# Two chained 3x3 convolutions: the first in fp32 on sixteen 32x32 tiles, the second in bf16 on 32x32 tiles, x in a ring of 20 chunks

## Chip, cores and metric

The kernel runs on one core of a Trainium2 chip. The metric is the device time of one execution, in microseconds (us); lower is better. The other seven cores of the chip do nothing.

## What is computed

x holds 16 images of 16 channels and 512 x 512 pixels in fp32. Two layers follow each other, and each adds its result to its input.

```python
# layer 0: group norm, a kernel mixed per image out of three, 3x3 with reflected edges
x = x + _L0_conv_ref(_gn(x), w_experts, bias, fc_w, fc_b)
#   pooled  = mean over the image;  routing = softmax(pooled @ fc_w.T + fc_b)
#   kernels = einsum('bn,noihw->boihw', routing, w_experts)
# layer 1: group norm, quantised to integers by ONE maximum over all images, 3x3 with zero edges
x = x + _L1_conv_ref(_gn(x), weight_int8, scale_weight, bias)
#   scale_input = max(abs(x)) / 128
#   x_q = round(clip(x / scale_input, -127, 127));  acc = conv(x_q, weight_int8)
#   out = acc * (scale_input * scale_weight) + bias
```

Group norm (8 groups of two channels, so a group's mean and variance over the whole image) must be known before the first convolution of an image can begin. The maximum over all images must be known before the second layer can begin at all. So the program has two stages with a full stop between them: stage one reads x, makes the first convolution and writes the result y to `mid` in memory; stage two reads `mid`, quantises, makes the second convolution, adds and writes the output.

## The kernel before

An image is cut into 16 chunks (KC) of 128 partitions x 2048 fp32 (1 MiB each; 256 chunks in all, N). A partition holds one channel of one of eight places (four rows times two column parities), so that a 3x3 filter becomes a matmul with 128 input partitions and 128 output partitions, plus matmuls with 64 input partitions for what lies over the edge of such a block. `xs` holds the 16 chunks of one image.

**Stage one.** Per chunk:

- SyncE issues every DMA: `load_x` for the next image, and `store` for y. A load waits until VectorE has read the chunk for the last time (`low_done`).
- VectorE makes four `bn_stats` (L760) on each chunk of the next image as it lands, the low half of x (`low`, L894) and two maxima of squares (`greatest`, L901). Between two images it works out the norm, the routing and the weights (L769 to L879).
- The fp32 product is made of fp16 halves: x * rstd is split into a high half (`high`, ScalarE, L424) and a low half (`low`, VectorE), and the weights into `w16` and `w16low`. The convolution is the sum of three products: w16 x high, w16 x low, w16low x high.
- GpSimd copies the edge rows and mends the edge columns (`pads`, L332 to L347), since the reflected edges must be in the tile.
- TensorE (`conv`): per half chunk, `inner` makes 12 matmuls of 128 x 128 with 512 columns (L551), and `outer` 12 matmuls of 64 x 128 (L567), two of which run side by side on the two halves of the array. `half_done` tells ScalarE.
- ScalarE (`evacuate`) reads each half chunk out of PSUM twice: with the bias into y and with a sum (L444), and squared with a sum (L448).

PSUM (8 banks, `acc`) holds two chunks.

**Between the stages** the maxima of all chunks are drawn together (L1045 to L1075), and 40 matmuls (L686) are made on data nobody needs while the first chunks are quantised.

**Stage two.** Per chunk ScalarE scales (L524), VectorE clips and rounds in two operations (L1085, L1087, `integers`) and adds the result to x in two halves (L1100), TensorE (`conv1`) makes 12 matmuls of 128 x 128 and 24 of 64 x 128 in bf16 (L699, L704), and SyncE loads seven chunks ahead (AHEAD1) and stores. The last image of stage one stays in `xs` (its y is never written to `mid`), so stage two begins with it and needs no load for its first 16 chunks.

Each engine runs its own program in the order in which it is written; the semaphores named above are all that orders them.

## Time and profile before

| | us |
|---|---|
| median of 3 runs | 3608.26 (3606.49 to 3608.66) |
| the profiled execution's own time | 3608.01 |
| its span, first to last instruction | 3606.2 |
| TensorE / VectorE / ScalarE / GpSimd busy | 3509.9 / 3268.5 / 2189.7 / 638.9 |

The profile is of one execution on the chip. A group's busy time is the time in which at least one of its instructions ran, so instructions that overlap count once; "mean ns" is the duration of one. A matmul's duration holds the fill and drain of the array, which overlap with its neighbours', so it is longer than the distance between two of them. "PEclk" is the clock that was granted to TensorE in tenths of 2.4 GHz. "PEld" is TensorE's load of weights. Of an fp32 matmul the trace holds two records.

### The profile page before, as it was taken

To read this page: it belongs to the slowest core of one execution; us is meant where nothing else is said; L and a number is where in the kernel's file an instruction comes from. 1 tells how busy PE (TensorE), PEld (TensorE's weight loads), DVE (VectorE), ACT (ScalarE), POOL (GpSimd) and SP (SyncE) were. 2 spreads that over 40 slices of the span, in tenths; PEclk is the share of its full clock that TensorE was granted. 3 is DMA by queue.
4 is the path that set the end of the run, shared out by engine and by line. 5 is a ranking of instruction groups with operands and counts; after the bars stand their busy time and mean duration, and the time that the engine had idled before them with its cause. 6 is when DMAs were issued, how large, how long until landed. Compare 5 with 4: busy or idle time off the path is not lost.

```text
span 3606.2 us, 66157 instructions
## 1 busy us (share of the span) xinstructions
PE 3509.9 (97%) x22310; PEld 1515.7 (42%) x22310; DVE 3268.5 (91%) x3484; ACT 2189.7 (61%) x2609; POOL 638.9 (18%) x1526
## 2 busy tenths in 40 slices
PE   4999999999999999999999998999999999999999
PEld 1444444444444444444444443444444444444444
DVE  8999999999999999999999966888888888988988
ACT  2777777787787787777787784333333333333332
POOL 1233233233233233223233230000000000000000
PEclk7999999999999999999999999999999999999999
DMA  6766766666676676676676501899999999999998
GB/s 269 269 243 244 270 241 248 261 251 249 252 256 247 242 268 255 234 275 247 236 273 251 222 0 59 334 387 387 388 387 388 388 390 388 388 390 386 389 391 331
DMA packets 144874, 1043.35 MB, mean 289 GB/s; under 512 B 16464, under 2 KB 17488, under 8 KB 17744
## 3 DMA queue, kind: packets, MB, share of 16 engines
q1 hardware_dynamic: 144848, 1043.01, 76.4%
q8 instruction: 15, 0.25, 0.0%
q14 instruction: 11, 0.09, 0.0%
HBM read 522.33 MB, written 520.09 MB: 289 GB/s over the span
## 4 chain that ended last, share of the span: by engine, by line
PE 85%; DVE 5%; issue 4%; ACT 2%; POOL 2%; DMA 1%; DVEq 0%; ACTq 0%; POOLq 0%; SPq 0%
PE acc L699 37%; PE acc L551 31%; PE acc L567 15%; DVE w L810 1%; PE acc L704 1%; ACT hl L424 1%; ACT squared L448 1%; DMA xs<-in_x 1%; DVE maxs L901 1%; DVE bn L760 1%; POOL w L364 1%; ACT y L444 1%; DVE w16both L818 0%; DVE route L807 0%; PE acc L686 0%
## 5 line engine op out<-in xcount | busy, mean ns | idle before, releaser
L551 PE MATMUL acc<-hl,w16both 128*128 128x512 f16 x6144 | 1387.2, 380 | 12.3 <-ACT squared L448 12.3
L699 PE MATMUL acc<-hl,w 64*128 64x512 bf16 (+1 forms) x8832 | 1371.5, 377 | 0.0
L524 ACT ACTIVATE y<-xs,q_bias,q_scale 128x2048 f32 x256 | 536.5, 2096 | 845.4 <-DMA xs<-mid 751.7
L551 PEld LDWEIGHTS acc<-hl,w16both 128*128 128x128 f16 x6144 | 575.0, 97 | 794.9 <-issue 106.1
L699 PEld LDWEIGHTS acc<-hl,w 64*128 64x128 bf16 (+1 forms) x8832 | 585.8, 94 | 733.5 <-issue 194.8
L1100 DVE SCALAR_TENSOR_TENSOR xs<-acc,out_scale,xs 128x1024 f32 (+1 forms) x512 | 655.6, 1281 | 143.9 <-PE acc L699 143.9
L444 ACT ACTIVATE y<-acc,y_bias 128x1024 f32<-128x1024 f32 x480 | 533.2, 1111 | 411.8 <-PE acc L551 303.6
L901 DVE TENSOR_REDUCE maxs<-squared 128x1 f32<-128x1024 f32 x512 | 617.2, 1220 | 125.3 <-ACT squared L448 116.7
L567 PE MATMUL acc<-hl,w16both 64*128 64x512 f16 x6144 | 716.5, 377 | 13.4 <-ACT squared L448 13.4
L760 DVE BATCH_NORM_STATS2 bn<-xs 128x6 f32<-128x512 f32 (+1 forms) x1024 | 629.0, 687 | 4.0 <-DMA xs<-in_x 3.9
L894 DVE SCALAR_TENSOR_TENSOR hl<-xs,rstd,hl 128x2048 f16<-128x2048 f32 x256 | 601.6, 2350 | 13.4 <-ACT hl L424 8.1
L448 ACT ACTIVATE squared<-acc,sq_bias 128x1024 f32<-128x1024 f32 x512 | 567.9, 1109 | 21.8 <-DVE maxs L901 21.8
L424 ACT ACTIVATE hl<-xs,rstd 128x2048 f16<-128x2048 f32 (+1 forms) x256 | 511.2, 1997 | 0.4
L332 POOL TENSOR_TENSOR hl<-hl,ones 64x514 f16<-64x514 f16 x240 | 258.4, 1077 | 1229.1 <-DVE hl L894 1226.9
L567 PEld LDWEIGHTS acc<-hl,w16both 64*128 64x128 f16 x6144 | 273.1, 94 | 425.6 <-issue 103.3
L1087 DVE TENSOR_SCALAR hl<-y 128x2048 bf16<-128x2048 f32 x256 | 314.8, 1230 | 8.7
L1085 DVE TENSOR_SCALAR y<-y 128x2048 f32<-128x2048 f32 x256 | 311.8, 1218 | 2.3 <-ACT y L524 2.3
L704 PE MATMUL acc<-hl,w 64*128 64x256 bf16 (+1 forms) x672 | 135.4, 270 | 0.0
L448 ACT ACTIVATION_READ_ACCUMULATOR squared<-acc,sq_bias (+1 forms) x512 | 104.2, 203 | 0.0
L342 POOL TENSOR_TENSOR right_pads<-hl,is_right 128x32 f16<-128x32 f16 (+1 forms) x256 | 96.7, 378 | 1.3
L444 ACT ACTIVATION_READ_ACCUMULATOR y<-acc,y_bias x480 | 94.7, 197 | 0.0
L347 POOL TENSOR_TENSOR hl<-right_pads,left_pads 128x32 f16<-128x32 f16 (+1 forms) x256 | 82.5, 322 | 20.0
(129 smaller groups left out, 750.6 us busy)
## 6 DMA issues: line engine op xcount, KB each, us to landing
xs<-in_x SPq DMA_DIRECT2D x256, 1024.0 KB, 6.3
out<-xs SPq DMA_DIRECT2D x256, 1024.0 KB, 6.8
mid<-y SPq DMA_DIRECT2D x240, 1024.0 KB, 4.5
xs<-mid SPq DMA_DIRECT2D x240, 1024.0 KB, 9.1
we<-in_w_experts SPq DMA_DIRECT2D x1, 1152.0 KB, 12.0
cst<-in_consts SPq DMA_DIRECT2D x1, 640.0 KB, 4.1
hl<-hl SPq DMA_DIRECT2D x16, 32.1 KB, 4.0
w<-in_w_int SPq DMA_DIRECT2D x1, 384.0 KB, 3.0
```

The source lines that it names most:

```text
L424: nc.scalar.activation(hl[:, 0, slot(u, 0):slot(u, NB), 0:HB], patches(xs[:, k, :]), ACT.Copy, scale=rstd[:]).then_inc(high_done, 1)
L444: nc.scalar.activation(to, made, ACT.Identity, bias=y_bias[:], accum_out=sums[:, bass.ds(2 * n + h, 1)])
L448: nc.scalar.activation(squared[:, at], made, ACT.Square, bias=sq_bias[:], accum_out=squares[:, bass.ds(2 * n + h, 1)]).then_inc(y_done, 1)
L524: nc.scalar.activation(y[:, u % 2, :], xs[:, j * RING + u, :], ACT.Identity, scale=q_scale[:, bass.ds(b, 1)], bias=q_bias[:, bass.ds(b, 1) ...
L551: last = nc.tensor.matmul(acc[:, bank * W:(bank + 1) * W], w_[:, (2 * odd + t) * P:(2 * odd + t + 1) * P], hl[:, part, first:first + 2, t: ...
L567: made.append(nc.tensor.matmul(acc[:, bank * W:(bank + 1) * W], w_[rows, (4 + t) * P:(5 + t) * P], hl[rows, part, blocks_, t:t + HB], star ...
L699: return nc.tensor.matmul(acc[:, bank * W:(bank + 1) * W], w8[rows, weights * P:(weights + 1) * P], q16[rows, slots[0]:slots[1] + 1:step, ...
L760: last = nc.vector.bn_stats(bn[:, bass.ds(c * Q + q, 1), :].rearrange("p a s -> p (a s)"), xs[:, c, q * W:(q + 1) * W])
L894: nc.vector.scalar_tensor_tensor(out=hl[:, 1, at, 0:HB], in0=patches(xs[:, k, :]), scalar=rstd[:], in1=hl[:, 0, at, 0:HB], op0=ALU.mult, o ...
L901: nc.vector.tensor_reduce(out=maxs[:, bass.ds(2 * k + h, 1)], in_=squared[:, h * HALF:(h + 1) * HALF], axis=AX, op=ALU.max).then_inc(range ...
L1087: nc.vector.tensor_scalar(q16[:, slot(u, 0):slot(u, NB), 1:HB + 1], patches(y[:, u % 2, :]), ROUND - QMAX, ROUND, ALU.max, ALU.subtract).t ...
L1100: nc.vector.scalar_tensor_tensor(out=kept, in0=made, scalar=out_scale[:], in1=kept, op0=ALU.mult, op1=ALU.add).then_inc(out_done, 1)
```

## The change

**Layout.** A partition now holds a channel of one row of a row pair (32 partitions: two rows of 16 channels), and four such groups of 32 partitions lie above each other. A chunk is still a sixteenth of an image, but each row is 514 wide: the reflected columns come with x from memory. Four rows with the reflected edges come in a small array of their own, `ends`.

```diff
-R = P // C
-Q = 4
-KC = H // (R * Q)
+T = 32
+G = 4
+KC = H // (2 * G * G)
-CW = Q * W
+CW = G * W
+WP = W + 2
+SPARE = 4
+SLOTS = KC + SPARE
-HB = W // 2
-NB = 2 * Q
-SLOTS = NB + 1
-WP = HB + 2
-HALF = 2 * W
...
-        xs = sb("xs", [P, KC, CW], f32)
-        hl = sb("hl", [P, 2, RING * SLOTS, WP], f16)
-        q16 = hl[:, 0, :, :].bitcast(bf16)
-        w32 = sb("w32", [P, WCOLS], f32)
-        w16both = sb("w16both", [P, 2 * WCOLS], f16)
+        xs = sb("xs", [P, SLOTS, G * WP])
+        ends_x = sb("ends_x", [T, 2, 2, WP])
+        q16 = xs[:, SLOTS - 2:, :].rearrange("p s w -> p (s w)").bitcast(bf16).rearrange("p (u w) -> p u w", u=RING * G)
+        w32 = sb("w32", [P, 2, TAPS])
+        w8 = sb("w8", [P, TAPS1], bf16)
```

**SyncE.** x lies in 20 places instead of 16; the last four chunks of an image alternate between two sets of places. A load waits for the convolution of the chunk it replaces. All 16 images now go through `mid`, and the first image is loaded back while the last is convolved.

```diff
+        def chunk_of(i):
+            return (i + KC - LEAD) % KC
+        def slot_of(c, odd):
+            return c + SPARE if c >= KC - LEAD and odd else c
+        def rows_of(c, odd):
+            return xs[:, slot_of(c, odd), :].rearrange("p (a w) -> p a w", a=G)
...
+                def load_x(b, i, odd):
+                    sp.wait_ge(x_in[i % RING], 16 * (b * (KC // RING) + (i // RING + 1)))
+                    sp.sem_inc(load_turn, 1)
+                    c = chunk_of(i)
+                    sp.dma_start(xs[:, slot_of(c, odd), :], x[b, c]).then_inc(x_in[i % RING], 16)
...
+                def image(b, odd, left):
+                    for k in range(KC):
+                        n = b * KC + k
+                        if left > 1 or (left == 1 and k < KC - LEAD):
+                            sp.wait_ge(conv_done, 16 * n + 16)
+                            if k < KC - LEAD:
+                                load_x(b + 1, k + LEAD, 1 - odd)
+                            else:
+                                load_x(b + 2, k - (KC - LEAD), odd)
+                                if k == KC - 1:
+                                    load_ends(b + 2, odd)
+                        elif left == 0:
+                            if k < 2:
+                                sp.wait_ge(mid_out[k], 16 * (KC // 2 + 1))
+                            sp.wait_ge(conv_done, 16 * n + 16)
+                            sp.dma_start(xs[:, k, 0:CW], mid[k]).then_inc(first_in, 16)
+                        sp.wait_ge(y_done, n + (1 + AHEAD))
+                        sp.dma_start(mid[n], y[:, k % 2, :]).then_inc(mid_out[k % 2], 16)
```

**TensorE, first convolution.** No halves: fp32 x against fp32 weights, `w32`, with rstd and the identity (for "x +") in the weights. Each chunk has 48 matmuls `tops` (input rows -1 and 0 of an output pair) and 48 `bottoms` (rows 1 and 2), each 32 x 32 with 512 columns. Sixteen matmuls in a row go to sixteen different tiles of the array: four groups of input partitions times four of output partitions. `bottoms` waits for all of `tops` of its chunk, since both add into the same places of PSUM from different tiles. The waits for the next image's means and weights stand at chunks 14, 15, 0 and 1.

```diff
+                def quadrant(i):
+                    return slice(i * T, (i + 1) * T)
+                def settled():
+                    pe.sem_inc(tile_turn, 1)
+                def tops(k, odd):
+                    for dx in range(3):
+                        for a in range(G):
+                            for r in range(G):
+                                if k == 0 and a == 0 and r == 0:
+                                    rows = ends_x[:, odd, 0, :]
+                                else:
+                                    rows = rows_of(k, odd)[quadrant(r), a, :]
+                                at = (k % 2 * G + r) * W
+                                made = nc.tensor.matmul(acc[quadrant((a + r) % G), at:at + W], w32[quadrant(r), odd, dx * T:(dx + 1) * T],
+                                                        rows[:, dx:dx + W], start=(dx == 0), stop=False)
+                                if dx == 2:
+                                    made.then_inc(tops_done, 1)
+                def bottoms(k, odd):
+                    for dx in range(3):
+                        for a in range(G):
+                            for r in range(G):
+                                bank = (r - 1) % G
+                                if r > 0:
+                                    rows = rows_of(k, odd)[quadrant(r), a, :]
+                                elif a < G - 1:
+                                    rows = rows_of(k, odd)[quadrant(r), a + 1, :]
+                                elif k < KC - 1:
...
+                                made = nc.tensor.matmul(acc[quadrant((a + bank) % G), at:at + W],
+                                                        w32[quadrant(r), odd, (3 + dx) * T:(4 + dx) * T],
+                                                        rows[:, dx:dx + W], start=False, stop=(dx == 2))
+                                if dx == 2:
+                                    made.then_inc(conv_done, 1)
...
+                        pe.wait_ge(y_done, n + (AHEAD - 1))
+                        settled()
+                        tops(k, odd)
+                        if k == 0 or (k >= KC - 2 and left > 0):
+                            pe.wait_ge(y_done, n + AHEAD)
+                        if k == 0:
+                            centres(b)
+                        if k == KC - 2 and left > 0:
+                            group_means(b + 1)
+                        if k == KC - 1 and left > 0:
+                            mean_sums(b + 1, 1 - odd)
+                        pe.wait_ge(tops_done, 16 * n + 16)
+                        settled()
+                        bottoms(k, odd)
```

**ScalarE, VectorE, GpSimd, first stage.** `high`, `low`, `pads` and the split of the weights are gone. ScalarE reads PSUM once per chunk and squares y from its own copy. VectorE keeps the four statistics and one maximum. GpSimd subtracts the edge columns of each chunk, for the mean of y.

```diff
+                def differences(b, i, odd):
+                    pool.wait_ge(bn_done, b * KC + (i + 1))
+                    rows = rows_of(chunk_of(i), odd)
+                    nc.gpsimd.tensor_tensor(diff[:, odd, i * G:(i + 1) * G, :], rows[:, :, 0:2], rows[:, :, W:W + 2],
+                                            ALU.subtract).then_inc(diff_done, 1)
...
+                def evacuate(b, k, odd):
+                    n = b * KC + k
+                    act.wait_ge(mid_out[k % 2], 16 * (b * (KC // 2) + (k // 2 + 1)))
+                    act.wait_ge(conv_done, 16 * n + 16)
+                    nc.scalar.activation(y[:, k % 2, :], acc[:, k % 2 * CW:(k % 2 + 1) * CW], ACT.Identity,
+                                         bias=y_bias[:, odd:odd + 1]).then_inc(y_done, 1)
+                    act.wait_ge(y_done, n + (1 + AHEAD))
+                    act.wait_ge(range_done, n + (AHEAD - 1))
+                    nc.scalar.activation(squared[:, k % 2, :], y[:, k % 2, :], ACT.Square, bias=minus_mean[:, bass.ds(b, 1)],
+                                         accum_out=squares[:, bass.ds(n, 1)]).then_inc(square_done, 1)
...
+                def greatest(n, k):
+                    dve.wait_ge(square_done, n + 1)
+                    nc.vector.tensor_reduce(out=maxs[:, bass.ds(n, 1)], in_=squared[:, k % 2, :], axis=AX, op=ALU.max).then_inc(range_done, 1)
...
+                    n = b * KC
+                    for k in range(KC - LEAD):
+                        greatest(n + k, k)
+                        if left > 0:
+                            if k == KC - LEAD - 1:
+                                base = image_base(b + 1)
+                                early_means(b + 1, 1 - odd, base)
+                            statistics(b + 1, k + LEAD, 1 - odd)
+                    if left == 0:
```

**TensorE, second convolution.** 144 matmuls of 32 x 32 with 512 columns per chunk, in four phases of 36. In a phase twelve of the sixteen tiles are in use, with three matmuls each; a phase waits for the twelve tiles of the one before.

```diff
+                    def cell(r, bank, phase, tap, col, place, chunk, ends_phase):
+                        begins, finishes = opens(bank, col, phase)
+                        at = (half + bank) * W
+                        for_rows = no_row[quadrant(r), :] if chunk is None else q16[quadrant(r), chunk % RING * G + place, :]
+                        made = nc.tensor.matmul(acc[quadrant(col), at:at + W], w8[quadrant(r), tap * T:(tap + 1) * T],
+                                                for_rows[:, tap % 3:tap % 3 + W], start=(begins and tap % 3 == 0),
+                                                stop=(finishes and tap % 3 == 2))
+                        if ends_phase:
+                            made.then_inc(phase_done, 1)
+                    for phase in range(G):
+                        if phase > 0:
+                            pe.wait_ge(phase_done, 12 * G * n + 12 * phase)
+                            settled()
+                        for dx in range(3):
+                            for r in range(G):
+                                bank = (r + phase) % G
+                                far = (r + 2) % G
+                                cell(r, bank, phase, dx, r, bank, u, dx == 2)
+                                if bank > 0:
+                                    cell(r, bank, phase, 3 + dx, (r + 1) % G, bank - 1, u, dx == 2)
+                                else:
+                                    cell(r, bank, phase, 3 + dx, far, G - 1, u if far > 0 else None if first else u - 1, dx == 2)
+                                if bank < G - 1:
+                                    cell(r, bank, phase, 6 + dx, (r - 1) % G, bank + 1, u, dx == 2)
+                                else:
+                                    below = u if (far - bank) % G < G - 1 else None if last else u + 1
+                                    cell(r, bank, phase, 6 + dx, far, 0, below, dx == 2)
```

The matmuls at the start of the program (`warm`) and the 40 between the stages are gone. The second stage of VectorE, ScalarE and SyncE is as before, but for the place of the integers (`q16` lies in the last two places of `xs`) and that VectorE waits once per chunk for TensorE, not once per half.

What the engines' programs hold, row by row: first TensorE in stage one, one chunk before (L551 `inner`, L567 `outer`):

```order
L583 REGISTER_ALU
L587 REGISTER_ALU [waits pads_done]
L551 MATMUL acc<-hl,w16both 128x512 [waits y_done]
L551 MATMUL acc<-hl,w16both 128x512 x11
L567 MATMUL acc<-hl,w16both 128x512 x12
L587 ISA
L567 MATMUL acc<-hl,w16both 128x512 [waits y_done]
L567 MATMUL acc<-hl,w16both 128x512 x11
L551 MATMUL acc<-hl,w16both 128x512 x12
```

The same engine and place now (L425 `tops`, L445 `bottoms`):

```order
L484 REGISTER_ALU
L425 MATMUL acc<-xs,w 32x512 [waits y_done]
L425 MATMUL acc<-xs,w 32x512 x47
L495 ISA
L445 MATMUL acc<-xs,w 32x512 [waits tops_done]
L445 MATMUL acc<-xs,w 32x512 x47
```

48 matmuls with four starts become 96 with two waits: one on ScalarE (`y_done`) and one, `tops_done`, on TensorE's own matmuls.

VectorE in stage one, one chunk before (`maxs` are the maxima, `hl` the halves, `bn` the statistics):

```order
L900 ISA
L901 TENSOR_REDUCE maxs<-squared 128x1 [waits y_done]
L900 REGISTER_ALU
L901 TENSOR_REDUCE maxs<-squared 128x1 [waits y_done]
L760 BN_STATS bn<-xs 128x6 [waits x_in2]
L760 BN_STATS bn<-xs 128x6 x3
L892 REGISTER_ALU
L894 SCALAR_TENSOR_TENSOR hl<-xs,rstd,hl 128x8x256 [waits high_done]
```

and now:

```order
L654 REGISTER_ALU
L655 ISA [waits square_done]
L655 TENSOR_REDUCE maxs<-squared 128x1
L581 BN_STATS bn<-xs 128x6 [waits x_in2]
L581 BN_STATS bn<-xs 128x6 x3
```

The low half is gone, and one maximum over the whole chunk stands for two over halves.

TensorE in stage two, one chunk before:

```order
L724 REGISTER_ALU [waits out_done]
L699 MATMUL acc<-hl,w 128x512 [waits q16_done]
L699 MATMUL acc<-hl,w 128x512 x23
L733 ISA
L699 MATMUL acc<-hl,w 128x512 [waits edge_done]
L699 MATMUL acc<-hl,w 128x512 x5
L733 REGISTER_ALU
L699 MATMUL acc<-hl,w 128x512 [waits edge_done]
L699 MATMUL acc<-hl,w 128x512 x5
```

and now (`xs` is where the integers lie):

```order
L525 REGISTER_ALU [waits out_done]
L532 MATMUL acc<-xs,w 32x512 [waits q16_done]
L532 MATMUL acc<-xs,w 32x512 x35
L541 ISA
L532 MATMUL acc<-xs,w 32x512 [waits phase_done]
L532 MATMUL acc<-xs,w 32x512 x35
L541 REGISTER_ALU
L532 MATMUL acc<-xs,w 32x512 [waits phase_done]
L532 MATMUL acc<-xs,w 32x512 x35
L541 REGISTER_ALU
L532 MATMUL acc<-xs,w 32x512 [waits phase_done]
L532 MATMUL acc<-xs,w 32x512 x35
```

36 matmuls with two waits on its own work become 144 with three.

## Rows read from the trace of the kernel before

**Rows 1.** Page, parts 1, 2, 4: busy time, clock, DMA load, chain.

```profile
PE 3509.9 (97%) x22310; PEld 1515.7 (42%) x22310; DVE 3268.5 (91%) x3484; ACT 2189.7 (61%) x2609; POOL 638.9 (18%) x1526
...
PEclk7999999999999999999999999999999999999999
...
DMA  6766766666676676676676501899999999999998
...
PE 85%; DVE 5%; issue 4%; ACT 2%; POOL 2%; DMA 1%; DVEq 0%; ACTq 0%; POOLq 0%; SPq 0%
```

**Rows 2.** Windows; stretch, busy us of PE, PEld, DVE, ACT, POOL (instructions), clock, DMA share, GB/s.

```profile
60.00:74.00 14.00, 7.00 (x23) 4.18 (x24) 12.80 (x17) 2.19 (x3) 5.77 (x12) 0.50 0.37 130
74.00:2192.00 2118.00, 2089.93 (x12564) 884.96 (x12563) 1961.38 (x2314) 1642.30 (x2341) 621.81 (x1495) 1.00 0.64 237
2208.00:3606.00 1398.00, 1391.80 (x9541) 617.83 (x9539) 1238.87 (x1025) 536.54 (x256) 0.00 (x0) 1.00 0.96 372
2400.00:3500.00 1100.00, 1100.00 (x7564) 488.09 (x7559) 985.35 (x815) 427.60 (x204) 0.00 (x0) 1.00 1.00 388
```

**Rows 3.** Chain in order of time, first conv; start us, us, what.

```profile
1463.32 5.33 PE acc L551 x24
1468.65 2.71 PE acc L567 x22
1471.36 5.32 PE acc L551 x24
```

**Rows 4.** Page, part 5: costliest groups; busy us, mean ns, idle before.

```profile
L1100 DVE SCALAR_TENSOR_TENSOR xs<-acc,out_scale,xs 128x1024 f32 (+1 forms) x512 | 655.6, 1281 | 143.9 <-PE acc L699 143.9
...
L901 DVE TENSOR_REDUCE maxs<-squared 128x1 f32<-128x1024 f32 x512 | 617.2, 1220 | 125.3 <-ACT squared L448 116.7
...
L448 ACT ACTIVATE squared<-acc,sq_bias 128x1024 f32<-128x1024 f32 x512 | 567.9, 1109 | 21.8 <-DVE maxs L901 21.8
...
L424 ACT ACTIVATE hl<-xs,rstd 128x2048 f16<-128x2048 f32 (+1 forms) x256 | 511.2, 1997 | 0.4
...
L1087 DVE TENSOR_SCALAR hl<-y 128x2048 bf16<-128x2048 f32 x256 | 314.8, 1230 | 8.7
```

**Rows 5.** Timeline, first conv: four statistics, a column-sum read.

```profile
1504.79 2.47 DVE L760 BATCH_NORM_STATS2 bn<-xs 128x6 f32<-128x512 f32 x4
...
1508.44 0.20 ACT L448 ACTIVATION_READ_ACCUMULATOR squared<-acc,sq_bias  x1
```

**Rows 6.** Groups by form, TensorE, start-up and sums; records, busy us, mean ns.

```profile
L631 PE MATMUL acc<-cst 64*64 64x512 f32 x32 | 3.7, 595 | 0.0
...
L631 PE MATMUL acc<-cst 64*32 64x512 f32 x32 | 1.9, 595 | 0.0
...
L631 PE MATMUL acc<-w 32*32 32x512 bf16 x32 | 0.7, 379 | 0.0
...
L618 PE MATMUL acc<-sums_of_x,w 128*128 128x2 f32 x192 | 24.8, 257 | 13.5 <-DVEq L813 13.3
```

**Rows 7.** Timeline, VectorE, second conv before the first load.

```profile
2227.69 1.28 DVE L1100 SCALAR_TENSOR_TENSOR xs<-acc,out_scale,xs 128x1024 f32 x1 [0.56 <-PE acc L699]
...
2233.12 1.28 DVE L1100 SCALAR_TENSOR_TENSOR xs<-acc,out_scale,xs 128x1024 f32 x1 [0.56 <-PE acc L699]
```

**Rows 8.** Timeline: first conv's first and last matmuls, second conv's start.

```profile
69.55 1.01 PE L551 MATMUL acc<-hl,w16both 128*128 128x512 f16 x2
...
2193.02 1.48 PE L567 MATMUL acc<-hl,w16both 64*128 64x512 f16 x12
...
2208.28 2.09 ACT L524 ACTIVATE y<-xs,q_bias,q_scale 128x2048 f32 x1 [11.42 <-DVEq L1080]
```

**Rows 9.** DMA queues, 200 to 2080 us, then 2080 to 2320: code packets.

```profile
q8 instruction: 1, 0.02, 0.0%
...
q8 instruction: 8, 0.13, 0.2%
```

**Rows 10.** Waits, 2400 to 3500 us.

```profile
ACT y L524 <- DMA xs<-mid: 655.3, 198, 4.0
```

1141 lines of the change are left out of this document (407 added, 734 removed).

## The prediction

> **What bounds the kernel now.** Read the page's busy shares and the chain of waits first [rows 1]: TensorE is busy 97% of the span and carries 85% of the chain, at the full clock in all but the first of the 40 slices. The DMA line of the same rows cuts the run in two: about 6 to 7 tenths in the first half, 9 or more in the second. The table of windows [rows 2] gives the stages: the first convolution with TensorE at 2090 of 2118 us and the DMA at 237 GB/s, then the second at 388 GB/s and a DMA share of 1.00.
>
> In stage one the chain in order of time repeats 24 matmuls of L551 and 24 of L567 [rows 3]: from 1463.32 to 1471.36 is 8.04 us for a chunk. 512 columns at 2.4 GHz take 0.213 us; 24 turns of L551 and 12 of L567 (two side by side) are 36 x 0.213 = 7.68, so 0.36 us is left for the four block starts of a chunk, 0.09 each. The other engines have less to do per chunk: VectorE four statistics (2.47 [rows 5]), two maxima of 1.22 and the low half of 2.35 (busy 1961 of 2118 us [rows 2]), 7.3 us; ScalarE four passes of 1.1, one of 2.0 and four sum reads of 0.20 [rows 4, 5], 7.2 us; the DMA 2.10 MB, which at 388 GB/s is 5.4 us. The first convolution is TensorE's, 8.04 us a chunk.
>
> Stage two has three limits within 0.5 us. A chunk takes 2233.12 - 2227.69 = 5.43 us already in the first image, where nothing is loaded [rows 7]: that is TensorE, on which VectorE waits 0.56 us. Later the DMA has to move 2.097 MB, 5.40 us at 388 GB/s, and ScalarE waits for loads for 655 us [rows 10]. VectorE needs 2 x 1.28 (L1100) and two operations of 1.23 (L1087 and its like before it), 5.0 us [rows 4].
>
> **The change part by part.** The times of before [rows 8]: 69.6 us until the first matmul of the convolution, 2124.9 until the last one ends (2194.5), 13.8 until the second stage's first work at 2208.3, and 1398 to the end. 3606.2 is the span; 1.8 lies around it (3608.0 for the profiled execution, the median of the runs is 0.25 above).
>
> *First convolution, TensorE.* Before shows no fp32 matmul on 32 x 32 tiles, but two neighbours [rows 6]. The start-up made 16 fp32 matmuls (32 records, two each) on 64 x 64 tiles in 3.7 us: four tiles at a time are 8 turns, and (3.7 - 0.595) / 7 = 0.44 us a turn. 16 more on 64 x 32 tiles, eight at a time, took 1.9: (1.9 - 0.595) / 3 = 0.435. Twice the tiles, the same turn. And 32 bf16 matmuls on 32 x 32 tiles took 0.7 us, one duration of 0.379 and one more turn: 16 tiles do run together. So 96 fp32 matmuls, 192 records, 16 at a time: 12 turns x 0.435 = 5.2 us. Bounds: 12 x 0.427 = 5.1 (1024 cycles at 2.4 GHz) below; above, the 32 x 32 row read at its worst, (0.7 - 0.379) / 0.213 = 1.5 times the ideal turn, 7.8.
>
> The new wait: `bottoms` begins when all 16 last `tops` have ended, and behind it on TensorE stands everything else, the next chunk's `tops` too. The array empties: a record lasts 0.595 and a turn 0.435, so at least 0.16 us is exposed, plus the signals of 16 matmuls and a first weight load. No row shows TensorE waiting for itself. Below: 0. Above: one whole record and a load, 0.7. I take 0.45, nearer the record, since 16 signals come together. With 0.1 for the start of a chunk (the 0.09 above): 5.2 + 0.45 + 0.1 = **5.75 us a chunk**, 5.5 to 6.1 by the likely bounds.
>
> The Trainium skill, TensorE: Matmul & The Clock Gate (The cost: per-tile semaphore tail), gives 25 + 4.7 per tile + 26.3 ns per signal, 521 ns for 16 tiles and 16 signals. By that the chunk would be 5.82 and the total 18 us more. No row here shows such a tail.
>
> *What lies beside it.* DMA: 128 x 8224 B read and 1.049 MB written, 2.10 MB, 5.4 us at 388 GB/s (5.4 to 5.6 if the odd row length costs something). VectorE: 2.47 + a maximum over 2048 of at most 2 x 1.22 = 4.9. ScalarE: two passes of 2048 at 2.0 to 2.1 [rows 4] and one sum read, 4.4. All are below 5.75, the DMA by only 0.3: removing the halves frees 2.35 of VectorE and 2.0 of ScalarE, which is worth nothing by itself but is what lets 5.75 stand, since 7.2 would not. 256 x 5.75 = 1472, against 256 x 8.04 = 2058: **586 less**.
>
> *Between images.* 2124.9 - 2058 = 67 us now, 4.4 for each of 15 boundaries. The chain there (norm, routing, weights) shrinks: 3 weight operations over 192 columns in place of 768, no split, no first rows, all in fp32. But the last chunk's load waits for the convolution of chunk 11, statistics follow, and TensorE now waits at chunks 14, 15, 0 and 1. Following the program I find about 3 us a boundary, 45 to 48 in all: **19 less**; 0 to 60 by bounds.
>
> *Start.* The 16 loads and statistics stay. The preparation shrinks by about 8 us; without `warm` the first chunk runs at half clock either way (0.50 from 60 to 74 us [rows 2]), a little longer in fp32, +3: **5 less**.
>
> *Between the stages.* ScalarE's and VectorE's last passes are over whole chunks (+3), the correction of means is shorter (-1): **2 more**.
>
> *Second convolution.* 144 matmuls in four phases of 12 tiles with three each: 12 turns x 0.22 = 2.6 us, plus four drains. Each of 0.25 to 0.7: 3.6 to 5.4, I take 4.6. That is below VectorE (5.0) and the DMA (5.4). TensorE, which set 5.43, goes, and the DMA at 5.40 is late next; VectorE's wait for whole chunks is covered by the two halves of PSUM. The first 16 chunks fall to 5.1 (-5), the other 240 stay at 5.40 to 5.45 with more code to fetch, and the first chunks run at half clock without L686: **0 to 2 more**. The image that stayed on the chip now goes through `mid`: 16 more stores and 16 loads, all inside stage one's time per chunk, where the last image has no x to load.
>
> Sum: -586 - 19 - 5 + 2 + 2 = -606; 3608.0 - 606 = **3002 us**.
>
> **The rivals.**
>
> *The array does not carry 16 fp32 streams.* The start-up matmuls of a row group all read the same x; now four tiles of a group read different rows. If a turn is 1.5 times as long, the chunk takes 7.8 + 0.55 = 8.35, 256 x 2.6 = +666 on my sum: 3668, slower than before. It decides from 8.1 us a chunk (5.75 + 606/256), a turn of 0.63 us. For it: no row shows distinct streams. Against it: the turn did not move from four tiles to eight. At 7 us a chunk it would be 3320. The Trainium skill, same page (Measured speedup vs the span model), gives 10.6 times for 16 tiles, not 16, which would be this 1.5; but it measures one turn with its drain, and rows 6 show a second turn for less than 0.379.
>
> *TensorE falls to 1.2 GHz in stage two.* It would stream 2.6 of 5.4 us there, with four drains a chunk; before it never paused. A phase is then 3 x 0.427 + 0.5 = 1.78, a chunk 7.1: 256 x 1.67 = +428, 3430. Against it: at 1.2 GHz it would be busy nearly all the time, and rows 2 show the clock coming back under such work (0.50 until 74 us, 1.00 after). Part of the time would be 3100 to 3300.
>
> *Code is fetched late.* The loop of stage one now holds two images of 16 written-out chunks with 96 matmuls each. Before, the loops ran from 200 to 2080 us with one packet of code, and 8 came where straight code began [rows 9]; the new loop is some ten times as long. If each chunk waits 1 us for code: +256, 3258.
>
> *DMA-bound.* If TensorE's wait is nothing, the DMA sets 5.45: -77, 2925.
>
> **How the numbers follow.** The forecast, with the DMA-bound case, 0.66 (2890 to 3130); too few streams 0.12, of which 0.06 above 8.1; low clock 0.12; code 0.10. The likeliest is 3002. The range 2890 to 3310 holds the first case nearly whole, the code case and the milder half of the clock case, 0.8. What this kernel's runs tell from no change is about 0.2%. Slower: 0.06 for the streams and 0.02 for two cases together, 0.08; same 0.02; faster 0.90.
>
> **What would show it.** A chunk of stage one from one first L425 to the next: 5.75 us; a gap of 0.3 to 0.6 between the last L425 and first L445; ScalarE waiting for TensorE, VectorE near 85% busy, DMA share above 0.9. In stage two DMA 388 GB/s and share 1.00, TensorE pausing, clock 1.00. Wrong if L425's turns are longer than 0.45 us, if PEclk drops below 9 in stage two, if packets of code run through stage one and TensorE stops beside them, or if TensorE waits more than 5 us at chunk 0 of an image.

## The result: 4352 us, slower by a fifth

The changed kernel takes 4351.7 us (4343.2 to 4377.3 in 4 runs), the kernel before 3608.1 beside it: 1.207 times as long, 95% interval 1.202 to 1.212. 3002 was predicted, 2890 to 3310 the range. The forecast was wrong in sign and by 1350 us. A run over 1.5% longer than the fastest of its kernel counts as slow and is left out of such ratios; that concerns one run below.

The profile after, as its page has it (lines of parts 1 to 4 and the largest group of 5):

```profile
PE 3154.5 (73%) x86342; PEld 1536.1 (35%) x86342; DVE 2566.3 (59%) x2775; ACT 1580.4 (36%) x1057; POOL 133.5 (3%) x438
...
PEclk9999999999999999999997777787677777777777
DMA  7666666666666666676663676877567787767766
...
q8 instruction: 655, 10.73, 1.0%
...
issue 54%; PE 38%; DVE 5%; POOL 3%; DMA 1%; DVEq 0%; POOLq 0%; ACT 0%; SPq 0%; ACTq 0%
...
L532 PE MATMUL acc<-xs,w 32*32 32x512 bf16 x36768 | 1193.3, 474 | 829.7 <-issue 435.0
```

Against [rows 1] four things moved together: TensorE's busy share fell from 97% to 73% and no other engine's rose; the chain, 85% TensorE before, is now 54% "issue", time in which TensorE waited for nothing that the profile shows; the clock is at 0.6 to 0.8 through stage two; and the instruction queue, which brings the engines their code, moved 655 packets of 16 KB (256 instructions each) where the kernel before moved 15, one of them in the 1880 us of [rows 9]. By stage:

```profile
74.00:2301.00 2227.00, 1945.60 (x49164) 1002.27 (x49164) 1269.47 (x1626) 1039.77 (x797) 119.15 (x403) 0.99 0.67 243
2313.00:4341.00 2028.00, 1193.30 (x36864) 524.47 (x36864) 1237.99 (x1024) 535.89 (x256) 0.00 (x0) 0.75 0.69 259
```

(Windows, columns as in [rows 2].) Stage one: 2236 us from the first convolution's start at 65, 8.73 a chunk, where 5.75 was forecast. Stage two: 2028 us, 7.92 a chunk, where 5.43 was. The timeline of ScalarE's copies out of PSUM, one a chunk (start us, us, what, idle before and for whom), shows what kind of loss it is in stage one:

```profile
2239.54 1.97 ACT L356 ACTIVATE y<-acc,y_bias 128x2048 f32<-128x2048 f32 x1 [5.39 <-PE acc L445]
2246.61 1.97 ACT L356 ACTIVATE y<-acc,y_bias 128x2048 f32<-128x2048 f32 x1 [2.98 <-PE acc L445]
2256.96 1.97 ACT L356 ACTIVATE y<-acc,y_bias 128x2048 f32<-128x2048 f32 x1 [6.25 <-PE acc L445]
2264.03 1.97 ACT L356 ACTIVATE y<-acc,y_bias 128x2048 f32<-128x2048 f32 x1 [2.98 <-PE acc L445]
```

7.07, 10.35, 7.07: two losses on top of each other. An undisturbed chunk takes 7.07 us in this last image (6.96 to 7.0 in most of the others), not 5.75, and between such chunks stand others with 2 to 4 us more. In stage two, what the engines wait for from 2500 to 4300 us (us in total, times, longest):

```profile
PEld acc L532 <- issue: 1273.3, 1329, 8.2
...
DVE xs L778 <- PE acc L532: 694.9, 208, 15.7
...
ACT y L392 <- DMA xs<-mid: 59.0, 15, 4.5
```

TensorE's weight loads wait for their own issue, up to 8.2 us at once; the waits for loads of `mid`, 655 us in [rows 10], are down to 59.

### The profile page after: what moved, and what is told of

Read it like the earlier page. It is cut to its first block, busy times and chain, and to the rows that moved or that the text cites. A ratio compares the mean times of both kernels' runs of the same rounds, so it can differ in the third digit from the quotient of the medians.

```text
span 4341.4 us, 189249 instructions
## 1 busy us (share of the span) xinstructions
PE 3154.5 (73%) x86342; PEld 1536.1 (35%) x86342; DVE 2566.3 (59%) x2775; ACT 1580.4 (36%) x1057; POOL 133.5 (3%) x438
## 4 chain that ended last, share of the span: by engine, by line
issue 54%; PE 38%; DVE 5%; POOL 3%; DMA 1%; DVEq 0%; POOLq 0%; ACT 0%; SPq 0%; ACTq 0%
PE acc L532 29%; PE acc L425 4%; PE acc L445 4%; DVE xs L778 2%; DVE y L763 2%; POOL rstd L290 1%; POOL diff L285 1%; DMA xs<-in_x 1%; DVE bn L581 1%; DVE xs L765 0%; POOLq L283 0%; DVEq L784 0%; POOL masked L304 0%; DVEq L778 0%; DVE w L635 0%
## 5 line engine op out<-in xcount | busy, mean ns | idle before, releaser
L532 PE MATMUL acc<-xs,w 32*32 32x512 bf16 x36768 | 1193.3, 474 | 829.7 <-issue 435.0
L425 PE MATMUL acc<-xs,w 32*32 32x512 f32 x24480 | 1091.6, 608 | 95.4 <-issue 94.9
L445 PE MATMUL acc<-xs,w 32*32 32x512 f32 x24480 | 975.4, 601 | 156.7 <-issue 102.6
L532 PEld LDWEIGHTS acc<-xs,w 32*32 32x32 bf16 x36768 | 524.5, 96 | 1498.3 <-issue 1427.2
L655 DVE TENSOR_REDUCE maxs<-squared 128x2048 f32 (+1 forms) x256 | 584.6, 2284 | 736.2 <-ACT squared L361 731.3
L356 ACT ACTIVATE y<-acc,y_bias 128x2048 f32<-128x2048 f32 x256 | 503.4, 1966 | 1092.0 <-PE acc L445 1092.0
L425 PEld LDWEIGHTS acc<-xs,w 32*32 32x32 f32 x24480 | 592.6, 104 | 440.1 <-issue 287.4
L581 DVE BATCH_NORM_STATS2 bn<-xs 128x6 f32<-128x512 f32 x1024 | 629.8, 679 | 34.0 <-DMA xs<-in_x 30.5
L445 PEld LDWEIGHTS acc<-xs,w 32*32 32x32 f32 x24480 | 388.6, 103 | 700.2 <-issue 622.1
L361 ACT ACTIVATE squared<-y,minus_mean 128x2048 f32<-128x2048 f32 x256 | 512.6, 2002 | 31.7 <-ACT y L356 6.0
L765 DVE TENSOR_SCALAR xs<-y 128x2048 bf16<-128x2048 f32 x256 | 314.7, 1229 | 8.7
L425 PE MATMUL acc<-ends_x,w 32*32 32x512 f32 x96 | 60.8, 752 | 23.8 <-issue 16.7
L445 PE MATMUL acc<-ends_x,w 32*32 32x512 f32 x96 | 49.9, 599 | 0.0
```

Source lines behind the costliest of these rows:

```text
L356: nc.scalar.activation(y[:, k % 2, :], acc[:, k % 2 * CW:(k % 2 + 1) * CW], ACT.Identity, bias=y_bias[:, odd:odd + 1]).then_inc(y_done, 1)
L361: nc.scalar.activation(squared[:, k % 2, :], y[:, k % 2, :], ACT.Square, bias=minus_mean[:, bass.ds(b, 1)], accum_out=squares[:, bass.ds(n ...
L425: made = nc.tensor.matmul(acc[quadrant((a + r) % G), at:at + W], w32[quadrant(r), odd, dx * T:(dx + 1) * T], rows[:, dx:dx + W], start=(dx ...
L445: made = nc.tensor.matmul(acc[quadrant((a + bank) % G), at:at + W], w32[quadrant(r), odd, (3 + dx) * T:(4 + dx) * T], rows[:, dx:dx + W], ...
L532: made = nc.tensor.matmul(acc[quadrant(col), at:at + W], w8[quadrant(r), tap * T:(tap + 1) * T], for_rows[:, tap % 3:tap % 3 + W], start=( ...
L581: last = nc.vector.bn_stats(bn[:, odd, i * G + a, :], rows[:, a, 1:W + 1])
```

## The experiments

Three things had to be told apart: what an undisturbed chunk is made of (the rate of instructions, the array, the waits); whether the written-out code makes the rest; and whether the low clock of stage two is a cause of its own.

### TensorE by itself

`m1_rates` runs nothing but matmuls, in loops or written out, with a wait between stretches. A pair is one load of weights and one multiplication; an fp32 matmul is two pairs, so it makes two passes through its tile. A turn is one matmul, or one pass, on each of the tiles in use.

> The kernel computes nothing of the reference: it loads one chunk of x and lets TensorE run fourteen stretches of matmuls, each in a loop or written out, with a wait between them. Theory A (TensorE's instruction rate bounds): after the first full burst every load-and-multiply pair of a 32x32 tile takes some 37 ns, whatever it reads: fp32 (two pairs each) 1.18 us per turn of 16 tiles, bf16 0.59 us, the same where all tiles read the same columns, and the same with 128 columns in place of 512; fp32 and bf16 on 64x64 tiles keep the array's rate, 0.22 us per pass of 4 tiles (0.87 for fp32 if it takes four passes). Rival B (the array or the read ports can't carry 16 fp32 streams): fp32 is over 0.59 us per pass while bf16 is at 0.22 to 0.3, tiles with shared columns are faster, and 128 columns take about a quarter of 512. Theory C (code is fetched in blocks and stalls): the written-out stretches of the same matmuls show pauses of 1 to 3 us about every 128 pairs, the loops none; rival D (the pauses of the changed kernel come from waits or DMA alone): written out and looped take the same time. One in sixteen semaphores or sixteen in sixteen: same time by A, longer by over 5 ns each if the counting costs. The loop of 432 matmuls (864 instructions) shows whether a body of that size still runs without pauses: A and C say yes, as the loops of the kernel before did with some 1200.

Windows inside seven of the stretches (columns as in [rows 2], without ACT); the pace is the length over PE's count:

```profile
11.00:83.00 72.00, 72.00 (x2265) 52.70 (x2260) 0.00 (x0) 0.00 (x0) 1.00 0.00 0
85.00:158.00 73.00, 73.00 (x2304) 55.33 (x2293) 0.00 (x0) 0.00 (x0) 1.00 0.00 0
160.00:231.00 71.00, 71.00 (x2274) 49.65 (x2243) 0.00 (x0) 0.00 (x0) 1.00 0.02 4
234.00:258.00 24.00, 24.00 (x1611) 19.47 (x1585) 0.00 (x0) 0.00 (x0) 1.00 0.00 1
260.00:306.00 46.00, 25.30 (x1646) 20.15 (x1620) 0.00 (x0) 0.00 (x0) 1.00 0.02 4
308.00:389.00 81.00, 81.00 (x762) 34.32 (x756) 0.00 (x0) 0.00 (x0) 1.00 0.00 0
600.00:658.00 58.00, 58.00 (x1719) 55.00 (x1720) 0.00 (x0) 0.00 (x0) 1.00 0.00 1
```

In order: fp32 on 32x32 tiles, 31.8 ns a pair; the same with all tiles reading the same columns, 31.7; the same written out, 31.2; bf16, 14.9; bf16 written out, 27.9; fp32 on 64x64 tiles, 106.3, a quarter of which is 26.6; bf16 with every matmul counted, 33.7. So theory A falls: instructions can follow at 15 ns a pair and less (12.7 with 128 columns, at a clock of 0.83). What is left of it is that sixteen narrow fp32 tiles take 0.51 us for a turn of one pass each, 1.2 times the 0.43 of wide ones, whatever they read.

The code theory held in one half: written-out bf16 stops every 128 pairs, the timeline shows it,

```profile
262.33 1.99 PE L47 MATMUL acc<-b 32*32 32x512 bf16 x128 [0.96 <-issue]
...
266.07 1.99 PE L47 MATMUL acc<-b 32*32 32x512 bf16 x128 [1.74 <-issue]
```

one block of 256 instructions per 3.5 to 3.7 us, but written-out fp32, which uses a block in 128 x 31.2 ns = 4.0 us, did not stop at all. Blocks come ahead of their use, and in these stretches TensorE stops only where it is through a block before the next is there.

`m2_rates` adds the kernel's pattern of counts and waits, longer loops, and transfers beside. (A count is a matmul's increment of a semaphore.)

> Computes nothing of the reference: fourteen stretches of matmuls, the last five beside 1 MB transfers. The first rates kernel showed 32 ns per load-and-multiply pair for fp32 on 32x32 tiles (26.6 is the rate on 64x64), 15 for bf16, 34 where every bf16 matmul counts a semaphore, and 16 KB of written-out code every 3.5 us. Theory A2: 7.0 us a chunk is 192 pairs x 32 ns = 6.1 plus the price of 32 counted matmuls and two waits. Then (3), 3 turns, the third counted and waited for, takes 3.5 us, and (4), one count, under 3.35; if a count costs fp32 nothing, (2) stays at 32 ns and (3) and (4) are alike. (1), another order of tiles: 32 ns if the limit is per instruction, over 2 ns apart if tiles are in each other's way. (5), a phase of the second convolution: 1.33 us; (6), one count: 1.33 if the drain is the price, under 1.15 if the twelve counts are. (7) and (8), loops of 1536 and 2048 instructions: 15 ns where the body stays in the code store, 27 where not. (9), fp32 64x32 tiles: 53 ns at the array's rate, 64 if narrow tiles cost the same surplus. (10), beside transfers, looped: 32 ns. (11), written out beside transfers both ways: pauses of 1 to 3 us, 37 to 45 ns per pair, where alone it showed none (31.3); rival: transfers don't touch the code's path, 32 ns. (12), bf16: 16 KB every 6 to 7 us, 50 ns per pair. (13) and (14), one transfer at a time: between.

The windows lie in stretches (3) to (12), one line each, in order:

```profile
161.00:258.00 97.00, 80.45 (x2287) 35.08 (x2300) 0.00 (x0) 0.00 (x0) 1.00 0.00 0
261.00:350.00 89.00, 80.14 (x2290) 34.89 (x2272) 0.00 (x0) 0.00 (x0) 1.00 0.00 0
352.00:420.00 68.00, 40.40 (x1704) 21.02 (x1716) 0.00 (x0) 0.00 (x0) 1.00 0.00 0
422.00:477.00 55.00, 40.24 (x1692) 20.86 (x1692) 0.00 (x0) 0.00 (x0) 1.00 0.00 0
480.00:541.00 61.00, 52.59 (x3747) 48.41 (x3728) 0.00 (x0) 0.00 (x0) 1.00 0.01 2
543.00:710.00 167.00, 98.24 (x5062) 68.94 (x5037) 0.00 (x0) 0.00 (x0) 0.82 0.02 5
711.00:772.00 61.00, 60.81 (x1145) 33.79 (x1137) 0.00 (x0) 0.00 (x0) 1.00 0.00 0
775.00:852.00 77.00, 74.35 (x2274) 54.77 (x2249) 0.00 (x0) 0.00 (x0) 0.98 0.71 219
854.00:952.00 98.00, 80.52 (x2274) 44.40 (x2274) 0.00 (x0) 0.00 (x0) 0.97 0.65 211
955.00:1018.00 63.00, 34.36 (x1618) 24.32 (x1595) 0.00 (x0) 0.00 (x0) 0.81 0.64 210
```

(3) Three fp32 turns (six of one pass) and a wait for 16 counts: 97 / 2287 x 96 = 4.07 us, against 3.05 for the passes, so the wait costs 1.0; (4) with one count 3.73. (5) and (6), a phase of the second convolution: 1.44 us with twelve counts, 1.17 with one. Counts at a drain cost 0.34 us for 15 of them, 0.27 for 11, 23 to 25 ns each. The Trainium skill, TensorE: Matmul & The Clock Gate (The cost: per-tile semaphore tail), says that the increments of tiles serialize, 26.3 ns each, and these runs agree to 4 ns.

(7), a loop of 1536 instructions, keeps 16.3 ns a pair; (8), 2048, takes 33.0: its body is fetched anew each time round (47 packets in the 167 us), and the clock reads 0.82 beside those stops.

Then the part that the kernel lives in: written-out fp32 beside transfers (11) takes 43.1 ns where it took 31.2 alone, while the loop beside the same transfers (10) takes 33.9. One transfer at a time (13, 14) gave 36.4 and 35.8, the latter for bf16 in place of 38.9 (12). A block lasts 128 pairs, so beside the transfers one came every 5.5 us in (11) and every 5.0 in (12), against 3.6 alone. A block of code is late when the DMA is busy.

The Trainium skill, Runtime: NRT & Kernel Launch (Instruction fetch mechanics), has TensorE's store as 128 KiB, 2048 instructions, refilled in blocks of 16 KiB, and the cost of crossing a block as mostly hidden. The block and the size agree with (7), (8) and the 128 pairs. Hidden the cost was for written-out fp32 with the DMA idle (31.2 ns a pair, against 31.8 looped), but not for bf16 (27.9 against 14.9), nor for fp32 beside transfers (43.1 against 33.9); there the measurement decides.

### Undo the written-out code, stage by stage

> The changed kernel with the second convolution's TensorE code as one loop over four chunks (1152 instructions) in place of a loop over the twelve chunks' worth that stood in its body; the missing rows at an image's top and bottom are therefore taken from the neighbouring chunk and not left out. Nothing else differs. Theory (code fetch stalls TensorE and the stalls drop its clock): the instruction queue shows about 280 packets fewer, the granted clock of stage two is back to 0.95 or more, a chunk takes 5.3 to 5.6 us in place of 7.93, and the whole 3,710 to 3,790 us. Rival 1 (the four waits per chunk for TensorE's own matmuls, or the light use of the array, drop the clock whatever the code does): packets go, the clock stays at 0.75 to 0.8, a chunk takes 7 to 7.5 us, the whole 4,110 to 4,240. Rival 2 (the time is in the instruction rate or the array alone): no change, 4,330 to 4,370.

In the changed kernel this code is a loop over images whose body holds twelve chunks' worth, 12 x 288 = 3456 instructions, more than the 2048 of (8):

```
-                with pe.Fori(0, B) as b:
-                    for u in range(RING):
-                        conv1(b, 0, u, u == 0, False)
-                    with pe.Fori(1, KC // RING - 1) as j:
...
+                with pe.Fori(0, N // RING) as j:
+                    for u in range(RING):
+                        conv1(0, j, u, False, False)
```

3704.6 us (1.027 of before, 1.026 to 1.029): the theory, rivals 1 and 2 out. 647 us went with a loop statement. This run takes a wrong row at an image's edges; `second_loop_rows` is the same with the edges computed, so it computes the whole reference:

```
+                    nc.scalar.activation(no_row[part_, :], q16[part_, chunk * G + place, :], ACT.Identity,
+                                         scale=inside[part_, bass.ds(j, 1)]).then_inc(rows_done, 1)
```

> The changed kernel with the second convolution's code in one loop over four chunks (1152 instructions and some waits), now with the rows beyond an image's edges as zeros: ScalarE makes, once per four chunks each, the two 32-partition rows that may be zero (a multiplication by 0 or 1), and TensorE waits for them. The reference is computed in full. Theory (the code's fetching was stage two's whole loss): stage two takes 5.37 to 5.45 us a chunk, as in the looped experiment whose edges were wrong, the clock is at 0.95 or more, the whole 3,700 to 3,720. Rival (the two waits more per four chunks, or the 128 copies on ScalarE, are on the path): over 5.55 a chunk, 3,750 or more.

3706.1 us (1.028, 1.026 to 1.030). Its windows, inside stage two and over all of it:

```profile
2500.00:3500.00 1000.00, 642.27 (x26952) 333.63 (x26932) 905.13 (x749) 455.49 (x281) 0.00 (x0) 1.00 1.01 392
2313.00:3698.00 1385.00, 883.41 (x36864) 460.26 (x36864) 1238.07 (x1024) 623.18 (x385) 0.00 (x0) 0.99 0.96 376
```

1385 us, 5.41 a chunk, DMA share 1.01, clock 1.00: what the prediction had for this stage. The same 36864 matmuls with the same four waits a chunk ran at a clock of 0.75 with the long body. So the low clock isn't from the waits or the lightly used array; it goes where the stops for code go. It does not come with every such stop, though. The written-out bf16 stretch of `m1_rates` stops for 1.0 to 2.0 us at each block and reads 1.00; (8) and (12) of `m2_rates` also have stops of 3.3 to 4.8 us and read 0.82 and 0.81; and in stage two of the changed kernel TensorE stands still for up to 7.3 us (its timeline):

```profile
3196.90 1.46 PE L532 MATMUL acc<-xs,w 32*32 32x512 bf16 x27 [7.27 <-issue]
```

Stage one, with stops mostly of 2 us or less, reads 0.99. How the 643 us between 2028 and 1385 divide into the stops themselves and the slower passes behind them is not told apart: the loop took both away. The pace of the blocks alone doesn't give them, as the queue moved only 225 packets in the 1800 us from 2500, one in 8.0 us.

For stage one the same can't be done with x as it lies: its slots repeat only after 32 chunks. So both runs multiply constants, and the looped one repeats two chunks:

```
-                                    rows = rows_of(k, odd)[quadrant(r), a, :]
+                                rows = we[:].rearrange("p e t -> p (e t)")[quadrant(r), 16 * a:16 * a + WP]
...
+                            with pe.Fori(1, KC // 2 - 1) as j:
+                                middle(b, j, 0)
+                                middle(b, j, 1)
```

> The changed kernel with the first convolution's matmuls multiplying constants (the experts' weights as rows, the identity's taps as weights), 192 load-and-multiply pairs a chunk as before, so that twelve of the sixteen chunks of an image can run in a loop over two chunks (768 instructions). All waits, copies, statistics and transfers stay; the values computed are others. Theory (code fetch): the looped chunks take 7.06 us each with no pauses, the four written-out ones of an image 8.7 to 9; stage one 256 x 7.06 + 64 x 1.7 = some 1,920 us in place of 2,237, the whole some 4,030. Rival (pauses come from waits for other engines or DMA): stage one stays at 2,200 to 2,240. Rival (the array can't carry sixteen different streams of real rows): a looped chunk differs from 7.06 by more than 0.3 us.

> The control of the looped one: the same constants as rows and weights, the code written out as in the changed kernel. By the code theory it takes what the changed kernel takes, 8.7 us a chunk in stage one and some 4,350 us in all, with chunks of 7.06 where no block of code falls in; if the values or the place of the rows mattered, it would be apart from that by more than 1%.

The control took 4299.7 us, 1.2% less than the changed kernel and so just past the 1% that was set as the mark; a second, slow run took 4372.6. But its chunks alternate as the changed kernel's do, and stage one, where alone it differs, ends at the same place: the last copy out of PSUM starts at 2302.0 in the profiled execution (the second run), at 2295.9 in the changed kernel. So the data and the place of the rows make no difference that shows. The looped one took 4101 (1.137; 1.130 to 1.144), and stage two begins at 2084.4 in place of 2312.8: 228 us less with 12 of 16 chunks looped. A looped chunk on TensorE and on ScalarE:

```profile
1115.09 3.77 PE L422 MATMUL acc<-we,cst 32*32 32x512 f32 x96
1119.01 3.40 PE L435 MATMUL acc<-we,cst 32*32 32x512 f32 x96 [0.15 <-PE acc L422]
1122.07 2.49 PE L422 MATMUL acc<-we,cst 32*32 32x512 f32 x59
```

```profile
1108.80 1.97 ACT L356 ACTIVATE y<-acc,y_bias 128x2048 f32<-128x2048 f32 x1 [6.22 <-PE acc L435]
1115.78 1.97 ACT L356 ACTIVATE y<-acc,y_bias 128x2048 f32<-128x2048 f32 x1 [2.79 <-PE acc L435]
1122.76 1.97 ACT L356 ACTIVATE y<-acc,y_bias 128x2048 f32<-128x2048 f32 x1 [2.79 <-PE acc L435]
```

6.98 us each, ten in a row. `bottoms` (L435) to the next `tops` is 3.06 us, six turns of a pass at 0.51; `tops` to `bottoms` is 3.92, the same plus 0.86 for the wait. That 317 us were expected and 228 came has a place too: the four chunks at an image's edge, still written out, took up to 15.8 us where the code of the next image begins. At one such place, at 315 us, TensorE stands 4.61 us for its own issue and then works at a clock of 0.50, at 0.85 us a pass in place of 0.51.

The last experiment on this writes out the code of the kernel before:

```
-                with pe.Fori(0, B - 1) as b:
+                for b in range(B - 1):
```

(and so for the other two loops over chunks and the one over images in stage two)

> The kernel before with all of TensorE's loops over chunks and images written out (some 22,000 load-and-multiply pairs, 2.8 MB of code); nothing else differs. It issues some 96 instructions a chunk in stage one and 74 in stage two, so a block of 256 instructions lasts 21 and 19 us, against 3.5 to 7 us that a block takes to come. Theory (a block is fetched ahead while the one before it runs, and TensorE stalls only where it runs through a block faster than the next one comes): no stall, same time within 0.5%, 3,600 to 3,625 us, with some 175 packets on the instruction queue in place of 15. Rival (each block boundary stalls TensorE for 1 to 2 us, however slowly it runs): some 94 blocks in stage one, 8.04 us a chunk being TensorE's own work there, make it 100 to 190 us longer, 3,710 to 3,800.

3608.6 us, 1.0003 of before (0.9993 to 1.0013), with

```profile
q8 instruction: 176, 2.88, 0.3%
```

Writing out code costs nothing by itself. Before uses a block in 21 us in stage one (96 instructions in 8.04 us); the changed kernel uses one in 7.0 / 1.5 = 4.7, and they come every 5.6 us on average: 268 packets between 500 and 2000 us of the changed kernel's queues,

```profile
q8 instruction: 268, 4.39, 1.1%
```

### Fewer instructions in stage one

If instructions are the price, fewer of them should help, and half of the output pairs can save some: where their two row pairs lie side by side in rows 0-63 or 64-127 of the array, one 64x32 matmul replaces two 32x32.

> The same with the first convolution on fewer instructions: where an output pair's two row pairs lie side by side in the array's rows 0-63 or 64-127 (half of the pairs), one 64x32 matmul takes the place of two 32x32; so 72 matmuls and 288 instructions a chunk in place of 96 and 384, at the same passes of the array (two halves of three passes). Its code still doesn't repeat within 32 chunks. Theory (a chunk of stage one costs its passes at 32 ns per 32x32 pair and 53 per 64x32 pair, 0.43 us per half for the drain, and the code's blocks come every 5.6 us beside the transfers): passes 2 x (3 x 0.85 to 1.02) + 0.86 = 6.0 to 7.0 us, code 1.125 blocks x 5.6 = 6.3 us, together 6.9 to 7.4 a chunk where 8.74 stood; stage one ends at 1,860 to 1,970, the whole 3,260 to 3,370, faster than the kernel before. Rival 1 (the pauses follow from transfers or waits, not from the number of instructions): 8.5 us a chunk, 3,640. Rival 2 (tiles of 64 and of 32 rows side by side hold each other up): the passes take up to 1.3 us each, 8.7 a chunk, 3,700.

```
+                            made = [tile(k, odd, 1, a, "top", dx, True, False), tile(k, odd, 3, a, "bottom", dx, True, False)]
...
+                            whole = tile(k, odd, 2, a, "both", dx, True, True)
```

23,992 us, 6.65 times before: rival 2, far beyond its price. TensorE's weight loads, in time:

```profile
1001.69 0.18 PEld L451 LDWEIGHTS acc<-xs,w 64*32 64x32 f32 x2 [1.66 <-issue]
1003.53 0.18 PEld L451 LDWEIGHTS acc<-xs,w 32*32 32x32 f32 x4 [1.66 <-issue]
1005.38 0.18 PEld L451 LDWEIGHTS acc<-xs,w 64*32 64x32 f32 x2 [1.66 <-issue]
```

1.84 us for each change of height, one or two tiles at work at a time. A pass alone took 0.85, twice the 0.427 of 1024 cycles at 2.4 GHz, although the granted clock reads 0.999. `m3_heights` looked at that by itself.

> Computes nothing of the reference: nine stretches of matmuls by themselves. What made a pass 0.85 us and the kernel with tiles of two heights 6.6 times as long? Theory H (a change of height waits until the array is empty): (2) and (3), heights alternating in fp32, take some 3.7 us per six passes at 0.85, or 1.9 us where a pass takes 0.43; (5), the same in bf16, 0.2 us a pass plus the drains; (4), three turns of each height, costs only one drain per change, 3 x 1.02 + 3 x 0.85 + 2 x 0.3. Theory S (a pass by itself takes 0.85, two or more in the same quarter of the array overlap): (8), one fp32 tile over and over, shows 0.85 per pass, and (6) and (7), eight and four tiles, lie between. Theory C (TensorE runs at its lower level when little of it works, though the granted clock reads 1.0): (9), one 128x128 fp32 tile over and over, 0.43 per pass, and (8) 0.85; by S (9) would be 0.85 too if nothing overlaps.

```profile
72.00:257.00 185.00, 185.00 (x572) 25.95 (x570) 0.00 (x0) 0.00 (x0) 1.00 0.00 0
509.00:568.00 59.00, 59.00 (x1424) 22.06 (x1400) 0.00 (x0) 0.00 (x0) 1.00 0.00 1
570.00:823.00 253.00, 253.00 (x717) 47.16 (x715) 0.00 (x0) 0.00 (x0) 0.51 0.00 0
1032.00:1131.00 99.00, 99.00 (x117) 19.95 (x116) 0.00 (x0) 0.00 (x0) 0.50 0.00 0
```

The lines are stretches (2), (4), (5) and (8). (2) Heights in turn: 6 passes in 185 / 572 x 6 = 1.94 us, the 1.9 of theory H at 0.43 a pass. (4) Three turns of each height: 59 / 1424 x 144 = 5.97, against 3.07 + 2.56 for the passes: 0.17 a change. (5), heights in turn in bf16, and (8), one fp32 tile alone, read 0.51 and 0.50, and the fp32 tile takes 0.85 a pass there. So heights never overlap here, each change waits for an empty array, and the 0.85 of `first_64` fits the 1.2 GHz level; why its clock reads 0.999 stays open. Nor does the level follow the number of tiles at work alone: (6) and (7), with eight and four tiles of 32 rows a turn, read 0.50, while (2), with one or two, reads 1.00. The Trainium skill, TensorEngine Tiling (Array Packing) (Key Properties), says that changing the tiling mode drains TensorE, which is what these rows show.

With the heights apart:

> The run with 64-row tiles showed that tiles of 32 and of 64 rows never run side by side: each change of height drained the array, and a pass took 0.85 us. Here they are apart: per chunk one phase of three turns with sixteen 32-row tiles (the upper row pairs of this chunk's odd outputs, the lower ones of the chunk before), then one of three turns with eight 64-row tiles; an image ends with one phase of eight 32-row tiles alone. Two changes of height a chunk, at the waits that were there already. 72 matmuls and 288 instructions a chunk, written out; the second convolution looped. The reference is computed in full. Theory (instruction count and code supply, then passes): 3 x 1.02 + 3 x 0.85 + 2 x 0.43 = 6.5 us, code 1.125 blocks x 5.6 = 6.3 us, so 6.6 to 7.1 a chunk; per image some 6 us more; stage one ends at 1,850 to 1,980, the whole 3,250 to 3,380, faster than the kernel before. Rival 1 (a 64-row fp32 pass takes 0.85 us in the kernel in any order): 3 x 1.7 + 3.07 + 0.86 = 9 us a chunk, 3,850. Rival 2 (the copy out of PSUM, now beside the 2.6 us of the 64-row phase alone, is late): 0.5 to 1 us a chunk more, 3,450 to 3,600.

```
+                            if k < KC:
+                                made += [tile(k, odd, s, a, "top", dx, True, False) for s in (1, 3)]
+                            if k > 0:
+                                made += [tile(k - 1, odd, s, a, "bottom", dx, False, True) for s in (1, 3)]
```

3575.1 us, 0.991 of before (0.989 to 0.993): below both kernels, though below the one before by under 1%, and 200 us above what was expected. Undisturbed chunks took 7.0 and not 6.5 us, and every second image began 22 us after the last chunk of the one before, where the loop over image pairs jumps back (12 without a jump). The copies out of PSUM around that place:

```profile
323.58 1.97 ACT L363 ACTIVATE y<-acc,y_bias 128x2048 f32<-128x2048 f32 x1 [1.93 <-PE acc L455]
346.18 1.97 ACT L363 ACTIVATE y<-acc,y_bias 128x2048 f32<-128x2048 f32 x1 [18.41 <-PE acc L455]
```

Both named a remedy: the wait that is met last comes last, and that loop is written out.

> The run with the two heights apart took 3,575 us: its undisturbed chunks 7.0 us (TensorE idle 0.87 us before each 32-row phase, behind three waits one after the other, the slowest of them first), with 8 to 11 us about every third to fourth chunk, 12 us from image to image within the pair of images that its loop's body holds, and 22 us where the loop jumps back to the body's start. Here that loop over image pairs is written out for TensorE too (no jump back, nothing cached less than before, since the body never stayed in the code store), and the wait for TensorE's own 64-row products, which is met last, comes last of the three. Theory: seven jumps x some 10 us = 70 us less, and 0.1 to 0.4 us less in each of 240 phases, 25 to 95 us where code is there in time; the whole 3,410 to 3,490. Rival (the 22 us are the state of the odd image, not the jump; the waits are met together whatever their order): 3,560 to 3,580.

```
-                with pe.Fori(0, B // 2 - 1) as g:
+                for g in range(B // 2 - 1):
```

3431.3 us, 0.951 of before (0.950 to 0.952), 920 less than the changed kernel, with the whole reference computed. The same copies, around the same image and in it:

```profile
316.02 1.97 ACT L363 ACTIVATE y<-acc,y_bias 128x2048 f32<-128x2048 f32 x1 [1.85 <-PE acc L455]
328.73 1.97 ACT L363 ACTIVATE y<-acc,y_bias 128x2048 f32<-128x2048 f32 x1 [8.52 <-PE acc L455]
...
342.11 1.97 ACT L363 ACTIVATE y<-acc,y_bias 128x2048 f32<-128x2048 f32 x1 [2.26 <-PE acc L455]
348.64 1.97 ACT L363 ACTIVATE y<-acc,y_bias 128x2048 f32<-128x2048 f32 x1 [2.33 <-PE acc L455]
```

12.7 us where 22.6 stood, and undisturbed chunks at 6.53, as the sum of passes and waits had it. Every fourth to seventh chunk still takes 8 to 11 us, which is laid to code here and not shown by a run of its own. Stage two takes 1384 us, as in `second_loop_rows`. Stage one's last copy starts at 2021.2 in place of 2295.9, 275 us earlier; 256 x (6.99 - 6.53) = 118 of these are the shorter undisturbed chunk, the rest fewer and shorter stops.

The two edits were made together; that the first saved the 0.5 us a chunk and the second the 10 us a jump is where they act, not measured apart. The trace of `first_64_apart` does show what stood at the jump (TensorE's timeline):

```profile
328.87 1.10 PE L455 MATMUL acc<-xs,w 32*32 32x512 f32 x8 [5.55 <-issue]
```

a stop of 5.55 us for code, and behind it some 10 us at a clock of 0.50, with passes of 0.86 us in place of 0.43. In `first_64_written` TensorE goes on without a stop for code at this place, at 1.00. In the changed kernel the same jump costs less: 13.5 to 15.1 us from image to image with it, 10.8 to 11.6 without.

## Why the prediction was wrong, step by step

The profiled execution took 4343.2 us, 1341 above the forecast: 716 are stage one's (2236 against 1472 + 48), 628 stage two's (2028 against 1398 + 2), and the rest of the run is 3 shorter.

- **The pass of 16 fp32 tiles.** Forecast 0.435, measured 0.51: 12 x 0.076 = 0.91 us a chunk, +234. The step that failed is the reading of [rows 6]: the four- and eight-tile rows were carried to sixteen tiles, which cost a fifth more. The rival "the array does not carry 16 fp32 streams" had this direction, but not its cause (shared columns made no difference) nor its 1.5; what was held against it, that the turn did not move from four tiles to eight, said nothing of sixteen. Where the fifth comes from isn't shown; eight tiles of 64x32 don't have it (53.3 ns a pair, (9) of `m2_rates`).
- **The wait between `tops` and `bottoms`.** Forecast 0.45 within 0 to 0.7, measured 0.86: +0.4, and the start of a chunk costs 0 in place of 0.1. Together +79. The bound of one record and a load left out that the 16 counts follow each other: 15 of them cost 0.34 us in (3) against (4) of `m2_rates`. Even with one count the wait cost 0.68 there; that this is the second pass of each tile, which stands behind the last turn, is likely but no run shows it apart. With the longer pass and the longer wait, 5.75 becomes 6.98.
- **Code.** Priced at 1 us a chunk in stage one, chance 0.10, and called "more code to fetch" for 0 to 2 us in stage two. This is the step that turned the sign. In stage one 8.73 - 6.98 = 1.75 a chunk, 448 us, less the 48 forecast for boundaries. 228 of these went with the loop of `first_const_looped`; the other 172 lie mostly at the four chunks at an image's edge, where stops for code, the slower clock behind them and the boundary's own waits were not told apart. In stage two it is all of the miss, since the looped stage takes 1385 us, 15 under the forecast. [rows 9] had shown the queue; what was missing is the pace: 384 instructions in 7 us ask for 1.5 blocks, one in 4.7 us, and blocks came one in 3.5 us at best with the DMA idle and one in 5.0 to 5.6 us beside the transfers. Missing too was that a body longer than TensorE's store is fetched again at every round, with the longest stops.
- **Clock in stage two.** The rival said 7.1 us a chunk at the lower level from four drains. The level came (0.75), by another way: with the drains kept and the code looped it is 1.00. It was called unlikely since TensorE would be busy at that level; it was not, as it waited for code (busy 1193 of 2028 us).
- **The second convolution's own time.** Forecast 4.6 within 3.6 to 5.4, measured 5.3, four phases of 1.33: the drains were 0.67 each and not 0.5. It cost nothing, as the DMA's 5.4 stood above it, but by 0.1 us and not by 0.8.
- **Right:** the DMA as the limit of the second convolution (5.41 a chunk once looped, against 5.43), the start (65 against 64.5), ScalarE's and VectorE's loads in stage one, and that distinct rows are no hindrance. Three of the signs that it named for being wrong are what came: turns of L425 over 0.45 us, PEclk below 9 in stage two, and packets of code in stage one with TensorE stopping beside them.
- **The range** failed because the code case was priced by itself in one stage: stalls, the clock and the longer pass add up.

## What to carry to other kernels

Smaller tiles buy concurrency with instructions. Before going from 48 matmuls to 96 or 144 for the same work, divide the instructions of a chunk by 256 and its time by that. At 4.7 and 5.8 us a block beside busy transfers TensorE starved, at 21 us it did not; between lies no run. Where the blocks would go too fast, code should stay in a loop that fits (1536 instructions did, 2048 did not), or TensorE starves, and where the stops are long its clock falls with them. And where the loop can't close (here the slots of x repeat only after 32 chunks), merge tiles, keep one tile height per phase, put the wait that is met last at the end, and count few matmuls at a drain.

## What the runs showed of the hardware that was not expected

- A loop of 1536 instructions runs from TensorE's store (16.3 ns a pair), one of 2048 doesn't (33.0).
- Code blocks came one per 3.5 us at best with the DMA idle, per 5.0 and 5.5 us beside 210 GB/s of transfers ((12) and (11)), and per 5.6 us on average in stage one of the changed kernel (242 GB/s), though they are 1% of the bytes.
- In `first_64_apart` a jump back to code that isn't in the store was a stop of 5.55 us and some 10 us at half clock behind it: 22 us between images, where straight code had 12 to 15.
- Tiles of 32 and 64 rows did not run together in any run; a kernel that alternates them took 6.65 times as long as the one before.
- Waits of TensorE for its own matmuls, four a chunk with twelve of sixteen tiles in use, don't lower its clock (1.00). Stops for code of 3.3 us and more went with a lower one (0.75 over stage two, 0.82 in (8), 0.50 right behind a stop of 4.61 or 5.55 us), stops of up to 2.0 us did not (1.00). fp32 on one to eight tiles of 32 rows read 0.50 in (6) to (8) of `m3_heights`.
